# Cross-attention on one core: float32 scores instead of three split matmuls, and the next x split under the softmax

## The edit

- Scores: one float32 matmul for each half of the array in place of three float32r ones (40 for a group in place of 120). q is copied from PSUM once by ScalarE, in float32; the low parts of q and of the keys, made by VectorE, are gone, and so is half of the tile with the keys.
- x: all five parts of the next group's x are split under the softmax, none at the end of the values. VectorE's orders of maxima, sums, outputs and x parts change, and ScalarE rounds the last block of o after the fourth score copy and not after the second.
- Setup: the buffers w_hi and w_lo no longer lie over q, some small buffers lie over others, the mask is made without low parts of q between its steps, and the loads of keys and values for the loop wait for it.

```diff
@@ attention_kernel
-        qT_hi, qT_lo = sb("qT_hi", [P, KD, GQ], F32R), sb("qT_lo", [P, KD, GQ], F32R)
-        k_parts = sb("k_parts", [P, KD, 2, PW], F32R)
+        qT = sb("qT", [P, KD, GQ])
+        k_diag = sb("k_diag", [P, KD, PW])
...
-        def q_hi_part(act, g, m):
+        def move_q(act, g, m):
             act.wait_ge(q_ready, KD * g + m + 1)
-            nc.scalar.activation(qT_hi[:, m, :], l_bank[(m + 1) % 2][:], ACT.Copy).then_inc(q_hi_done, 1)
-
-        def q_lo_part(dve, g, m):
-            dve.wait_ge(q_hi_done, KD * g + m + 1)
-            nc.vector.tensor_tensor(qT_lo[:, m, :], l_bank[(m + 1) % 2][:], qT_hi[:, m, :].bitcast(F32), ALU.subtract).then_inc(q_lo_done, 1)
+            nc.scalar.activation(qT[:, m, :], l_bank[(m + 1) % 2][:], ACT.Copy).then_inc(q_moved, 1)
...
@@ score_units
-                for n, (q, part) in enumerate(((qT_hi, 0), (qT_hi, 1), (qT_lo, 0))):
-                    for r in range(2):
-                        rows = slice(r * HP, (r + 1) * HP)
-                        ins = nc.tensor.matmul(s_bank[(2 * u + r) % 6][:, i * PW:(i + 1) * PW], q[rows, m, q_cols], k_parts[rows, m, part, :], start=n == 0, stop=n == 2)
-                        if i == RUN - 1 and n == 2:
-                            ins.then_inc(score_ready, 1)
+                for r in range(2):
+                    rows = slice(r * HP, (r + 1) * HP)
+                    ins = nc.tensor.matmul(s_bank[(2 * u + r) % 6][:, i * PW:(i + 1) * PW], qT[rows, m, q_cols], k_diag[rows, m, :], start=True, stop=True)
+                    if i == RUN - 1:
+                        ins.then_inc(score_ready, 1)
...
@@ ScalarE, scores and softmax
-                        if n == 1:
+                        if n == 3:
                             oT_part(g - 1, KD - 1)
...
                     scores(g)
-                    split_x(g + 1, 1 - u, b + u, x0, 3)
+                    split_x(g + 1, 1 - u, b + u, 0, 2)
                     for t in range(GT):
                         exponentials(act, g, t, 0)
                         if t == 0:
-                            split_x(g + 1, 1 - u, b + u, 3, KD)
+                            split_x(g + 1, 1 - u, b + u, 2, KD)
...
@@ ScalarE, values
-                        if s == KD - 1 and x_after:
-                            split_x(g + 2, u, b + 1, 0, 1)
                         for p in (2 * s, 2 * s + 1):
                             move_pv(g, p)
-                        if s == KD - 1 and x_after:
-                            split_x(g + 2, u, b + 1, 1, X_AHEAD)
...
@@ VectorE, softmax
+                    maxima(dve, g, 0)
                     oT_part(g - 1, KD - 1)
-                    for t in range(GT):
-                        maxima(dve, g, t)
+                    maxima(dve, g, 1)
+                    maxima(dve, g, 2)
                     output(g - 1, 1 - u, 0)
+                    maxima(dve, g, 3)
+                    split_x(g + 1, 1 - u, 0, 2)
+                    output(g - 1, 1 - u, 1)
                     sums(dve, g, 0)
-                    split_x(g + 1, 1 - u, x0, 3)
-                    output(g - 1, 1 - u, 1)
+                    split_x(g + 1, 1 - u, 2, 3)
+                    output(g - 1, 1 - u, 2)
                     sums(dve, g, 1)
                     split_x(g + 1, 1 - u, 3, 4)
-                    output(g - 1, 1 - u, 2)
+                    output(g - 1, 1 - u, 3)
                     sums(dve, g, 2)
                     split_x(g + 1, 1 - u, 4, KD)
-                    output(g - 1, 1 - u, 3)
+                    output(g - 1, 1 - u, 4)
                     sums(dve, g, 3)
-                    output(g - 1, 1 - u, 4)
...
-                    else:
-                        k_lo_part(dve, g // GPB + 1)
-                    for m in range(Q_AHEAD):
-                        q_lo_part(dve, g + 1, m)
```

More of the change, by code:

```diff
@@ L24 @@
 Q_AHEAD = 2
-X_AHEAD = 2
 def attention_kernel(nc, xT_dram, textT, ipT, bbox, w_q, w_k, w_v, w_k_ip, w_v_ip, w_out, b_out, grid_x, grid_y, outT):
@@ L85, in attention_kernel @@
         xT_hi_done, xT_lo_done = sem("xT_hi_done"), sem("xT_lo_done")
-        q_ready, q_hi_done, q_lo_done = sem("q_ready"), sem("q_hi_done"), sem("q_lo_done")
-        k_zeroed, k_raw_loaded, k_hi_built, k_built = (sem(n) for n in ("k_zeroed", "k_raw_loaded", "k_hi_built", "k_built"))
+        q_ready, q_moved = sem("q_ready"), sem("q_moved")
+        k_zeroed, k_raw_loaded, k_built = (sem(n) for n in ("k_zeroed", "k_raw_loaded", "k_built"))
         l_bank = bank[6:8]
@@ L122, in q_steps, with k_head, build_k @@
                 ins.then_inc(q_ready, 1)
-        def q_hi_part(act, g, m):
+        def move_q(act, g, m):
             act.wait_ge(q_ready, KD * g + m + 1)
-            nc.scalar.activation(qT_hi[:, m, :], l_bank[(m + 1) % 2][:], ACT.Copy).then_inc(q_hi_done, 1)
-        def q_lo_part(dve, g, m):
-            dve.wait_ge(q_hi_done, KD * g + m + 1)
-            nc.vector.tensor_tensor(qT_lo[:, m, :], l_bank[(m + 1) % 2][:], qT_hi[:, m, :].bitcast(F32), ALU.subtract).then_inc(q_lo_done, 1)
-        def k_head(part, j):
-            return k_parts[j * DH:(j + 1) * DH, :, part, j % 2 * KEYS:(j % 2 + 1) * KEYS]
-        def k_hi_part(act, b, raw=None):
+            nc.scalar.activation(qT[:, m, :], l_bank[(m + 1) % 2][:], ACT.Copy).then_inc(q_moved, 1)
+        def k_head(j):
+            return k_diag[j * DH:(j + 1) * DH, :, j % 2 * KEYS:(j % 2 + 1) * KEYS]
+        def build_k(act, b, raw=None):
             if raw is None:
@@ L139, in k_hi_part @@
             for j in range(HPT):
[L140 to L146, removed]
+                nc.scalar.activation(k_head(j), raw[j * DH:(j + 1) * DH], ACT.Copy).then_inc(k_built, 1)
         def load_k(sp, b):
@@ L209, in score_units @@
                 if t == 0:
-                    pe.wait_ge(q_lo_done, KD * g + m + 1)
+                    pe.wait_ge(q_moved, KD * g + m + 1)
                 q_cols = slice(t * P, (t + 1) * P)
-                for n, (q, part) in enumerate(((qT_hi, 0), (qT_hi, 1), (qT_lo, 0))):
-                    for r in range(2):
-                        rows = slice(r * HP, (r + 1) * HP)
-                        ins = nc.tensor.matmul(s_bank[(2 * u + r) % 6][:, i * PW:(i + 1) * PW], q[rows, m, q_cols], k_parts[rows, m, part, :], start=n == 0, stop=n == 2)
-                        if i == RUN - 1 and n == 2:
-                            ins.then_inc(score_ready, 1)
+                for r in range(2):
[3 more added lines that the diff above has]
+                        ins.then_inc(score_ready, 1)
         def copy_scores(act, g, n):
@@ L265, in attention_kernel @@
             k_ip = sb("k_ip", [TI, D], F32, setup)
-            boxes = sb("boxes", [P, B * BOXES, 4], F32, setup)
-            inside_x = sb("inside_x", [P, 4, B * BOXES], F32, setup)
-            inside = sb("inside", [P, B, BOXES, TPB], F32, setup)
             with ExitStack() as context:
                 ctxT = sb("ctxT", [P, KC, 2, TT], F32R, context)
+                w_hi, w_lo = (sb(n, [P, RING, D], F32R, context) for n in ("w_hi", "w_lo"))
+            v_ip_lo, v_tail_lo = (sb(n, [TI, D], F32, setup) for n in ("v_ip_lo", "v_tail_lo"))
             v_text = sb("v_text", [P, BLOCKS, D], F32, setup)
-            v_ip, v_ip_lo, v_tail_lo = (sb(n, [TI, D], F32, setup) for n in ("v_ip", "v_ip_lo", "v_tail_lo"))
+            v_ip = sb("v_ip", [TI, D], F32, setup)
         res = sb("res", [P, 2, KD, GQ])
@@ L292, in attention_kernel @@
         k_ip_lo = v_raw[0:TI, :]
-        w_hi, w_lo = (t[:].rearrange("p m q -> p (m q)").rearrange("p (r d) -> p r d", r=RING) for t in (qT_hi, qT_lo))
+        inside = v_raw[:, 0:B * BOXES * TPB].rearrange("p (b m t) -> p b m t", b=B, m=BOXES)
+        spare = k_raw[:].rearrange("p m k -> p (m k)")
+        boxes = spare[:, 0:B * BOXES * 4].rearrange("p (n f) -> p n f", f=4)
+        inside_x = spare[:, B * BOXES * 4:2 * B * BOXES * 4].rearrange("p (e n) -> p e n", e=4)
         chunks = []
@@ L435, in _ @@
                         sp.dma_start(bias[:, 0:KD], b_out).then_inc(small_loaded, 16)
-                        sp.dma_start(boxes[:].rearrange("p n f -> p (n f)"),
+                        sp.dma_start(spare[:, 0:B * BOXES * 4],
                                      bbox.rearrange("(o b) m f -> o (b m f)", o=1).broadcast_to([P, B * BOXES * 4])).then_inc(small_loaded, 16)
@@ L457, in _ @@
                 sp.wait_ge(k_stored, 16)
+                sp.wait_ge(mask_step, 6)
                 def load_v(b):
@@ L511, in _ @@
                                         pattern=[[-1, P]], channel_multiplier=1).then_inc(ident_made, 1)
-                nc.gpsimd.memset(k_parts[:].rearrange("p m s c -> p (m s c)").bitcast(F32), 0.0).then_inc(k_zeroed, 1)
+                nc.gpsimd.memset(k_diag[:].rearrange("p m c -> p (m c)"), 0.0).then_inc(k_zeroed, 1)
                 mine = pool_chunks
@@ L648, in _ @@
                                          ACT.Copy, scale=SCALE).then_inc(k_text_act, 1)
```

(83 more changed lines are left out.)

## The computation

```python
q = split_heads(x @ w_q);  k, v = split_heads(text @ w_k), split_heads(text @ w_v)
k_ip, v_ip = split_heads(ip @ w_k_ip), split_heads(ip @ w_v_ip)
out_text = merge_heads(softmax(q @ k.T / sqrt(32)) @ v)
out_ip   = merge_heads(softmax(q @ k_ip.T / sqrt(32) + mask(bbox)) @ v_ip)
out = (out_text + out_ip) @ w_out + b_out + x
```

## The kernel as it stood

| | us |
|---|---|
| time, median of 3 runs (lowest to highest) | 878.45 (877.06 to 879.21) |
| span of the profiled execution | 875.5 |
| TensorE busy in it | 870.0 (99%) |
| VectorE busy | 704.6 (80%) |
| ScalarE busy | 585.0 (67%) |
| GpSimd busy | 494.1 (56%) |
| granted TensorE clock, all 40 slices | 9 tenths or more |

### Profiler output for the unedited kernel

One profiled execution on the slowest core, in us unless ns is written; L12 is line 12 of the kernel. 1 busy time (PEld: TensorE's weight loads), 2 busy tenths in 40 slices (PEclk: granted clock), 3 DMA queues, 4 the chain that ended last, 5 costly groups with the idle time before them and its releaser, 6 DMA issues.

```text
span 875.5 us, 15209 instructions
## 1 busy us (share of the span) xinstructions
PE 870.0 (99%) x5676; PEld 741.7 (85%) x5676; DVE 704.6 (80%) x1035; ACT 585.0 (67%) x987; POOL 494.1 (56%) x405
## 2 busy tenths in 40 slices
PE   9999999999999999999999999999999999999998
PEld 8899887888888888888888888888888888888877
DVE  6779888886978689796988779796888879786785
ACT  7766684856757585765768486675858477574773
POOL 0059776392746649283654729274563928465481
PEclk9999999999999999999999999999999999999999
DMA  9924223021030303003030301203030210300012
GB/s 318 381 77 136 83 77 127 1 65 72 1 128 1 135 1 112 17 7 129 2 127 1 136 1 42 87 1 136 1 128 1 88 47 2 120 25 37 2 48 73
DMA packets 34302, 65.15 MB, mean 74 GB/s; under 512 B 4545, under 2 KB 6849, under 8 KB 34113
## 3 DMA queue, kind: packets, MB, share of 16 engines
q1 hardware_dynamic: 33952, 62.84, 20.8%
q10 hardware_dynamic: 288, 1.44, 0.4%
HBM read 40.34 MB, written 23.59 MB: 73 GB/s over the span
## 4 chain that ended last, share of the span: by engine, by line
PE 95%; POOL 3%; DVE 1%; ACT 0%; DMA 0%; issue 0%; SPq 0%
PE bank L98 21%; PE bank L100 21%; PE bank L99 21%; PE bank L215 12%; PE bank L1215 8%; PE bank L1230 4%; PE bank L1231 4%; POOL prob L180 2%; PE bank L1113 1%; PE bank L1121 1%; POOL wo_lo L506 1%; PE bank L1125 1%; DVE xT_lo L112 1%; PE bank L1140 0%; DMA prob<-in_textT 0%; PE bank L1137 0%
## 5 line engine op out<-in xcount | busy, mean ns | idle before, releaser
L541 POOL TENSOR_TENSOR oT_lo<-o_raw,oT_hi 128x512 fp32r<-128x512 f32 x63 | 81.5, 1293 | 237.5 <-ACT oT_hi L712 237.3
L186 POOL TENSOR_TENSOR prob<-prob,inv 128x1120 f32<-128x1120 f32 x126 | 176.4, 1433 | 0.0
L180 POOL TENSOR_TENSOR prob<-prob,top 128x1120 f32<-128x1120 f32 x126 | 173.4, 1406 | 0.1
L967 DVE TENSOR_TENSOR o_raw<-bank,pv_part 64x512 f32<-64x512 f32 x160 | 110.2, 689 | 66.4 <-ACT pv_part L708 63.9
L98 PE MATMUL bank<-xT_hi,wq_hi 128*128 128x512 f32 x400 | 162.9, 407 | 0.0
L98 PE MATMUL bank<-oT_hi,wo_hi 128*128 128x512 f32 (+1 forms) x405 | 159.3, 393 | 1.1 <-DVE res L977 1.1
L100 PE MATMUL bank<-oT_hi,wo_lo 128*128 128x512 f32 (+1 forms) x405 | 156.8, 387 | 0.0
L99 PE MATMUL bank<-oT_lo,wo_hi 128*128 128x512 f32 (+1 forms) x405 | 156.6, 387 | 0.0
L100 PE MATMUL bank<-xT_hi,wq_lo 128*128 128x512 f32 x400 | 156.6, 391 | 0.0
L99 PE MATMUL bank<-xT_lo,wq_hi 128*128 128x512 f32 x400 | 155.8, 389 | 0.0
L708 ACT ACTIVATE pv_part<-bank 64x512 f32<-64x512 f32 x160 | 94.6, 592 | 59.0 <-PE bank L1231 56.5
(11 more groups left out here) (123 smaller groups left out, 1595.0 us busy)
## 6 DMA issues: line engine op xcount, KB each, us to landing
outT<-res SPq DMA_DIRECT2D x79, 256.0 KB, 6.7
xin<-in_xT SPq DMA_DIRECT2D x15, 1280.0 KB, 6.8
w_raw<-in_L_xattn_w_k SPq DMA_DIRECT2D x8, 320.0 KB, 5.5
w_raw<-in_L_xattn_w_k_ip SPq DMA_DIRECT2D x8, 320.0 KB, 5.9
w_raw<-in_L_xattn_w_v_ip SPq DMA_DIRECT2D x8, 320.0 KB, 4.6
w_raw<-in_L_xattn_w_v SPq DMA_DIRECT2D x8, 320.0 KB, 3.7
v_raw<-v_scratch SPq DMA_DIRECT2D x14, 140.0 KB
prob<-in_textT SPq DMA_DIRECT2D x8, 224.0 KB, 4.5
```

The lines of the kernel that those rows point to most:

```text
L180: ins = eng.tensor_tensor(s, s, top[:, t, n, :].unsqueeze(2).broadcast_to([P, HEADS, k1 - k0]), ALU.subtract)
L186: ins = eng.tensor_tensor(s, s, inv[:, t, n, :].unsqueeze(2).broadcast_to([P, HEADS, k1 - k0]), ALU.mult)
L967: nc.vector.tensor_tensor(o_raw[own, m % 2, :], v_bank[p % 2][own, :], pv_part[own, :], ALU.add).then_inc(pv_added, 1)
```

## On the chip

The edit saved 3.2% of the run time.

The kernel after takes 849.99 us (849.42 to 850.69, 4 runs) against 877.88 us (877.06 to 879.21, 4 runs) for the kernel before: ratio 0.9682, 95% interval 0.9669 to 0.9696. The forecast was 846 us, in a range of 838 to 872. The profiled execution has a span of 847.6 us, 27.9 less than before.

The account below looks back on a forecast made before the run. TensorE, busy 870.0 of 875.5 us, was taken to bound the kernel. Scores save 2.3 us a group, less 0.3 us lost to GpSimd: 2.0 x 16 = 32 us off 878.45, so 846 us, range 838 to 872.

Parts of the forecast that it names:

- The price of a float32 matmul: Scores on TensorE: 40 pairs of records at 114 ns, 4.6 us a group in place of 6.84, saving 2.3 us.
- the sum: Whole kernel: 2.0 us saved in each of 16 groups, 32 us off 878.45 us, giving 846 us.
- The halves run side by side: Scores on TensorE: the two halves' matmuls overlap, a pair taking 114 ns, and float32 keeps that.
- the chance of a slower kernel: Whole kernel: 0.18 for slower; float32 halves not overlapping or dearer records would give 907 us.
- The warm-up's price for a record, 213 ns: Scores on TensorE: each record costs 213 ns even in pairs, 8.5 to 8.7 us a group; slower had chance 0.18.
- the rival: Scores on TensorE: no overlap or warm-up price, 1.8 us more a group, kernel 907 us; slower had chance 0.18.
- What the order is for: ScalarE before the score copies: moving the x part starts copies about 0.5 us earlier, bringing maxima and GpSimd forward.
- The two x parts added under VectorE's softmax are as long as the low parts dropped.: VectorE's softmax: two added x parts are as long as the dropped q and k low parts, which were off the chain.
- GpSimd's cut of 0.3 us in a group: GpSimd's normalising before TensorE's transposes: 1.9 us of slack, so 0.3 of the 2.3 us saved is lost.
- 16 groups with the same gain: All 16 groups of 512 queries: each gains 2.0 us, 32 us in all.

## Afterwards

### Why the prediction was right, and where it missed

The main cause of the outcome is that TensorE's stretch of scores fell from 6.84 to 4.85 us in a group: 40 float32 matmuls, each two records, in place of 120 split ones. TensorE was 99% busy, so with the new order nearly all of it showed: 2.0 us in each of groups 1 to 14, 27.8 us, beside 27.9 in the span. With float32 scores and the old order of x parts, maxima, sums and outputs on ScalarE and VectorE the kernel gained only 11.7 us, so the new order is the condition for the other 16. The forecast named the shorter scores, with 846 us against 850 measured, and not what they needed of the order.

- **The price of a float32 matmul.** The forecast took 57 ns for a record, from the split matmuls, and 4.56 us for a group. It was 60.7 ns and 4.86 us: 0.3 us in a group, some 4.7 us in 16 groups. This is the term of the sum that was mis-sized most.
- **That 846 lies so near is in part luck.** The scores gave 4.7 us less than counted. Against that, GpSimd cost 2.9 us less than counted (1.9 in place of 4.8), and the setup, group 1 and the last group, which the sum took like any other, cost 2.0 us together. From the 31.7 us of the sum (16 times 2.28 less 0.3) these make the 27.9 measured.
- **The halves run side by side.** The forecast inferred it from a pair of split matmuls and one full transpose both taking about 110 ns. With both halves put on the same 64 rows a group's scores took 9.12 us, and one float32 record 114 ns. This is what the chance of a slower kernel hung on; had the halves not overlapped, the kernel would have taken some 912 us. The Trainium skill, in "TensorE: Matmul & The Clock Gate", Part 3 (Packing small matmuls — row/col tiling), says that small matmuls placed on different tiles of the array run concurrently; the 9.12 us against 4.86 agree.
- **The warm-up's price for a record, 213 ns.** It was rightly left as the rival only: float32 records of the scores took 60.7 ns in pairs.
- **What the order is for.** This step failed. The forecast credited it with an earlier start of GpSimd by 0.5 us. That start did come (GpSimd's first subtraction 5.8 us after the first score in place of 6.3), but it isn't what the order is worth. Float32 scores with the old order took 866.0 us: 16 us of the 28 were missing, though GpSimd ended 0.7 us ahead of the transposes. The spans of the two profiled executions differ by 16.9 us: 12.2 were in the scores' stretch and 6.9 in group 1, less 2.3 us that other stages gave back. With two x parts of ScalarE around the last products of the values, the banks for the third pair of score units came free late and the copies began late, and the shorter scores took 5.79 us in place of 4.85. The slower split scores had hidden just that: their stretch was 6.84 us in either order. With only the x parts moved away from there the stretch was 4.92 us, though the last block of o kept its old place.
- **"The two x parts added under VectorE's softmax are as long as the low parts dropped."** This holds only in some places. A low part of q reads PSUM and SBUF and takes 0.69 us. A low part of x reads two tiles in SBUF and takes 0.63 us when it gets through, but up to 2.55 us beside a GpSimd instruction. With float32 scores and all five x parts in the softmax, three of them behind the first sums, these three took 4.54 us, the outputs grew from 17.14 to some 19.96 us in nearly every group, and the kernel took 892.8 us. The change puts two x parts ahead of the second output instead, where they took 1.55 us, and the sums behind outputs; which of these moves is needed wasn't tried.
- **Each half alone.** The new order with split scores made the kernel 3.5 us slower, float32 scores with the old order 11.7 us faster, both together 27.9 us: the two halves of the change don't add up; the new order makes room for the shorter scores.
- **GpSimd's cut of 0.3 us in a group.** The sense was right, the size 2.5 times too large: 0.27 us in every second group, 1.9 us in place of 4.8. With most of GpSimd's mask addition left out these waits vanished, and the kernel took 847.3 us.
- **16 groups with the same gain.** The setup, whose chain of waits runs through GpSimd, gave 0.8 of 2.0 us. The last group gave none: TensorE waited 2.0 us there for outputs that ScalarE moves behind exponentials. The outputs of group 1 became 1.4 us shorter, with a wait of TensorE for VectorE gone that the forecast didn't count. These end effects and the second groups' 1.9 us together take 3.9 us off 31.8 (16 times 1.985), which leaves the 27.9.

### What to carry to other kernels

When a bottleneck's stretch gets shorter, look at what the other engines do at its beginning: a stretch that uses six banks in turn starts at the pace at which the former users leave them, and work that was free beside a slow stretch costs as soon as the stretch is fast. Move such work only to places checked against the engine that reads SBUF beside it: moving the same two x parts under the softmax, with the orders around them, gave 16 us in one set of places (850 against 866 us) and cost 27 us in another (893 against 866 us). And test a change of two halves by each half alone; here one half alone showed 11.7 of 27.9 us, the other a loss.

### What the runs showed of the hardware

VectorE and GpSimd hold each other up when VectorE reads two tiles in SBUF, and either of them can be the one that pays. In the kernel after (timeline, start us, us), twice an x part beside one GpSimd instruction of 1120 elements:

```profile
475.22 2.06 POOL L175 TENSOR_TENSOR prob<-prob,inv 128x1120 f32<-128x1120 f32 x1
475.36 2.48 DVE L111 TENSOR_TENSOR xT_lo<-xin,xT_hi 128x512 fp32r<-128x512 f32 x1
...
469.16 2.65 POOL L169 TENSOR_TENSOR prob<-prob,top 128x1120 f32<-128x1120 f32 x1
469.25 0.63 DVE L111 TENSOR_TENSOR xT_lo<-xin,xT_hi 128x512 fp32r<-128x512 f32 x1
```

In the first pair VectorE waits until GpSimd has ended (477.28) and ends 0.56 us later; in the second VectorE is not held up and GpSimd's instruction is 0.6 us longer. Which of the two pays can't be told from the starts of the records: GpSimd's begins first in both pairs, by 0.14 and 0.09 us. The Trainium skill, in "SBUF — State Buffer", section "SBUF: two separate sides", states that the two engines share a pair of ports under an exclusive lock, which a VectorE operation with two SBUF inputs takes too when GpSimd's operation reads SBUF; these rows agree in that one of the two waits for the other. A VectorE operation with one of its two inputs in PSUM was not held up: none of the 80 low parts of q in the kernel before took more than 0.69 us.

A matmul on 64 rows with 128 moving columns took about 112 to 114 ns alone in either form (split, or one of float32's two records) and 57 to 61 ns when paired with one on the other 64 rows. So a float32 matmul costs two records and not more, while the split product costs three.

TensorE's granted clock fell in a stretch of nothing but split matmuls on one half of the array, though TensorE was busy throughout: it was 1.00 (2.4 GHz) from 542.4 to 545 us on the timeline, 0.50 (1.2 GHz) from 550 to 566 us, and 1.00 again from 570 us, in the full-array matmuls that follow; the kernel took 1162 us. A split matmul took 112 ns at the first level and 213 ns at the second. The same placement in float32, 9.12 us in a stretch, kept a granted clock of 1.00 throughout. What makes the difference was not tried.
